# Global keys' scores moved behind two units of values, and the last expert load behind four gathers

**Profiler page.** How to read it: one execution, slowest core, us unless ns; L and a number is a source line. 1 busy time by engine, 2 the same in 40 slices (tenths; PEclk the granted TensorE clock), 3 DMA queues, 4 the chain that set the end, 5 groups by cost and what they waited for, 6 DMA issues and landing times.

```text
span 565.9 us, 10000 instructions; the slowest of 8 cores (557.5 to 565.9 us)
## 1 busy us (share of the span) xinstructions
PE 478.0 (84%) x3677; PEld 225.5 (40%) x3677; DVE 337.9 (60%) x706; ACT 278.9 (49%) x391; POOL 263.2 (47%) x289
## 2 busy tenths in 40 slices
PE   0679969998999998999999997134999999999940
PEld 0345543443344443444433344122555555555520
DVE  6287774556467773776655549780111376677684
ACT  0005216998577784777688842100222245455562
POOL 2400033768567683767587972003224355555320
PEclk9989977999999998999999999555999999999985
DMA  8799920998969492926839349937345578888674
GB/s 152 129 166 188 180 99 1 113 111 96 117 108 120 116 139 71 176 72 74 168 74 207 114 154 315 322 122 239 113 149 162 174 249 277 270 265 265 222 248 142
DMA packets 22726, 91.61 MB, mean 162 GB/s; under 512 B 3280, under 2 KB 3668, under 8 KB 20376
## 3 DMA queue, kind: packets, MB, share of 16 engines
q0 software_dynamic: 7984, 44.87, 44.3%
q1 hardware_dynamic: 12968, 39.81, 21.2%
q10 hardware_dynamic: 1728, 6.29, 3.8%
HBM read 94.38 MB, written 35.39 MB: 229 GB/s over the span
## 4 chain that ended last, share of the span: by engine, by line
PE 71%; DVE 12%; DMA 10%; ACT 3%; issue 2%; POOL 1%; SPq 0%; POOLq 0%
PE mp L985 23%; PE wb L678 10%; PE wb L753 7%; PE pv L718 7%; PE sp L704 7%; PE pv L721 5%; PE mp_t L968 3%; DMA XR<-xstd 3%; DMA RT<-rope 3%; PE wb L662 2%; DMA XB<-xfm 2%; ACT ES L1006 2%; PE pv L734 2%; DMA XG<-x1s,RI 2%; PE mp L895 1%
## 5 line engine op out<-in xcount | busy, mean ns | idle before, releaser
L592 POOL TENSOR_TENSOR ES<-ES,CB 128x256 bf16<-128x256 bf16 (+1 forms) x160 | 138.4, 883 | 125.2 <-ACT ES L1006 76.3
L1006 ACT ACTIVATE ES<-sp 128x1024 bf16<-128x1024 f32 (+2 forms) x160 | 143.1, 961 | 59.3 <-PE sp L704 59.3
L985 PE MATMUL mp<-EW,XGT 128*128 x624 | 142.3, 382 | 0.1
L1097 ACT CAST YB<-mp 128x1024 bf16<-128x1024 f32 x39 | 39.5, 1014 | 121.2 <-PE mp L985 121.2
L985 PEld LDWEIGHTS mp<-EW,XGT 128*128 128x128 bf16 x624 | 59.8, 98 | 66.0 <-issue 2.2
L612 POOL DMA_INDIRECT XG<-x1s,RI x39 | 37.0, 949 | 98.4 <-PE mp_t L968 56.4
L1582 DVE COPY XGT<-mp_t 128x1024 bf16<-128x1024 bf16 x39 | 27.0, 692 | 82.5 <-PE mp_t L968 82.4
L718 PE MATMUL pv<-ES,VB 128*64 128x512 bf16 (+2 forms) x448 | 68.8, 320 | 0.7 <-POOL ES L592 0.7
L721 PE MATMUL pv<-ES,CB 128*64 128x512 bf16 (+2 forms) x448 | 65.6, 307 | 0.0
L678 PE MATMUL wb<-XB,WQ 128*128 128x512 bf16 x256 | 61.4, 388 | 1.3 <-DVE VB L1218 1.3
L704 PE MATMUL sp<-QP,KB 64*128 64x512 bf16 (+2 forms) x448 | 54.9, 312 | 1.0 <-ACT ES L1006 0.3
(11 more groups left out here) (196 smaller groups left out, 610.2 us busy)
## 6 DMA issues: line engine op xcount, KB each, us to landing
ewb<-ewt POOLq DMA_DIRECT2D x6, 2048.0 KB, 21.8
EW<-ewb SPq DMA_DIRECT2D x6, 2048.0 KB, 17.3
ys<-YB SPq DMA_DIRECT2D x39, 256.0 KB, 3.8
XR<-xstd SPq DMA_DIRECT2D x16, 512.0 KB, 7.6
out<-ZA ACTq DMA_DIRECT2D x12, 512.0 KB, 4.5
XB<-xfm POOLq DMA_DIRECT2D x4, 1024.0 KB, 19.0
x1s<-AT SPq DMA_DIRECT2D x16, 256.0 KB, 9.3
EW<-ewt POOLq DMA_DIRECT2D x2, 2048.0 KB, 17.8
```

The costliest lines, as they stand in the source:

```text
L592: e.tensor_tensor(v, v, m, ALU.mult).then_inc(s_mask, 1)
L985: i = e.matmul(mp[a % 2][:, 512 * half:512 * (half + 1)], XGT[a % 2][:, 128 * ci:128 * (ci + 1)], EW[:, DynSlice(v + (1024 * ci + 512 * ha ...
L1006: e.activation(dst, src, AF.Exp, scale=0.125).then_inc(s_sr[n % 2], 1)
L1097: e.copy(YB[a % 2][:], mp[a % 2][:]).then_inc(s_yr, 1)
```

**Old kernel.**

- median of 3 runs: 569.53 us (569.3 to 570.55)
- profiled execution: 567.7 us
- span of the slowest core (core 1): 565.9 us
- spans of all cores: 557.5 to 565.9 us
- TensorE (PE) busy: 478.0 us, 84%
- VectorE (DVE) busy: 337.9 us, 60%
- ScalarE (ACT) busy: 278.9 us, 49%
- GpSimd (POOL) busy: 263.2 us, 47%
- load of expert 7 issued (core 1): 378.85 us
- first expert matmul (core 1): 391.72 us

**Task.**

```python
# per core: x [2048, 1024], 16 query heads, 4 key/value groups, head size 64
q, k, v = x @ Wq + bq, x @ Wk + bk, x @ Wv + bv
q, k = rope(q), rope(k)
mask = (abs(i - j) <= 256) | is_global[i] | is_global[j]
probs = softmax(q @ k.T / 8 + where(mask, 0, -inf))
x1 = layernorm(x + (probs @ v) @ Wo + bo)
logits = x1 @ gate_w.T                       # 8 experts
w, sel = top_k(logits, 2); w = softmax(w)
out = layernorm(x1 + sum_k w[k] * (x1 @ expert_w[sel[k]].T))
```

**Modification.** In steps 8, 16 and 24 the half projection now comes ahead of the global keys' scores, in TensorE's order, in VectorE's order and in the order of the work buffers. In all six steps with global keys, their scores come behind the first two units of values. The load of expert 7 also waits until the first gather into each of the four buffers has landed; SyncE's later orders, the stores of expert rows, stand behind it as before.

```diff
--- before.py
+++ after.py
@@ -205,10 +205,10 @@
         mid, end = first_half_at(i)
         if c < 3:
             turn(("q", c + 1, p))
+        if mid is not None:
+            turn(("o", mid, 0))
         if global_keys_at(i) is not None:
             turn(("egc", *global_keys_at(i)))
-        if mid is not None:
-            turn(("o", mid, 0))
         if transposes_at(i) is not None:
             turn(("t", transposes_at(i)))
         if second_half_at(i) is not None:
@@ -522,6 +522,8 @@
         converted_load(6)
 
         e.wait_ge(s_ix, 1)
+        for i in range(4):
+            e.wait_ge(s_rg[i], 16)
         converted_load(7)
         for a in range(NS):
             e.wait_ge(s_yr, a + 1)
@@ -863,12 +865,12 @@
                 scores(i + 1, 1)
             if c < 3:
                 queries(c + 1, p)
-            if global_keys_at(i) is not None:
-                global_keys(*global_keys_at(i))
             if mid is not None:
                 project(mid, 0)
             pv(i, 0)
             pv(i, 1)
+            if global_keys_at(i) is not None:
+                global_keys(*global_keys_at(i))
             if i + 1 < NSTEP:
                 scores(i + 1, 2)
             pv(i, 2)
@@ -1400,10 +1402,10 @@
                 x1_normalise(norm)
             if c < 3:
                 query_rope(c + 1, p)
+            if mid is not None:
+                projected(mid, 0)
             if global_keys_at(i) is not None:
                 global_key_mask(*global_keys_at(i))
-            if mid is not None:
-                projected(mid, 0)
             if var is not None:
                 x1_variance(var)
         gate_choice(gate_at(NSTEP - 1))
```

**Forecast.** TensorE was taken to bound the kernel, at 84% of the span. Attention 4.2 plus expert stage 4.0 gave 8.2 us off the slowest core, taken as 7.5: 562.0 us, range 559.0 to 565.5.

**Outcome.** The kernel now needs 1.1% less time.

The changed kernel takes 562.77 us (median of 4 runs, 560.63 to 563.44) against 569.76 us before (569.3 to 570.55). The ratio is 0.9892, 95% interval 0.9868 to 0.9916: faster by 1.1%.

A forecast was written before the change was run, and what follows sets the result against it.

The forecast's parts named there:

- The 0.7: Whole kernel: other cores may gain less from the gathers, so 7.5 us was taken instead of 8.2.
- The projection no longer waits for the rotated queries: Attention, second and third quarters' first steps: the half projection takes the free buffer, removing waits of 2.24 and 2.51 us.
- The global keys' scores find their buffer free: Same attention steps: rotation, some 3 us, runs behind projection and two units of values; full 4.75 us removed.
- Slow matmuls behind the gap: Third quarter's first step: eight matmuls took 3.33 us instead of 1.90; perhaps 1.4 us gained.
- Step 24 loses what the scores had hidden: Fourth quarter's first step, no queries projected: scores moved behind no longer hide a division; about 0.95 us lost.
- Later scores cost 0.3 us in the first quarter and nothing elsewhere: Other attention steps: ScalarE gets global scores later; 0.3 us lost in the first quarter, where it has little slack.
- The stated net: Attention as a whole: net gain 3.5 to 4.9 us, say 4.2.
- The gather shares the DMA engines with the 2 MB load: Expert stage start: TensorE waits 10.15 us for the first gather; holding the load back gains about 4 us.
- The late load doesn't hold up the stores enough to matter: Expert slots: the held-back load lands near 400 us, before the eighth slot needs it at about 415.
- The way to 571 us: Fourth and fifth expert slots: load over 25 us blocks stores, TensorE stalls some 10 us; slower given 0.03.

**Why the prediction was right, and where its steps were off.**

The prediction was 562.0 us, faster, in a range of 559.0 to 565.5; 562.77 was measured. The main cause of the gain is two waits of TensorE that became shorter: some 3.3 us (mean of the cores) where attention was reordered, and 3.25 us at the start of the expert slots. Either alone moves the time: with the attention part alone the ratio to the kernel before was 0.9958 (0.9939 to 0.9977), with the later load alone 0.9953 (0.9921 to 0.9985), and both together 0.9892 (0.9868 to 0.9916). Expert slots and routing took the same time within 0.03 us, so nothing was given back behind them.

The sum was read from the slowest core of the kernel before: 4.2 us for attention and 4.0 for the first gather, 8.2 in all, less 0.7 for the other cores. On that core (core 1) the touched attention steps gained 3.6 us and the gather stage 4.8, 8.5 in all; in the mean of the cores the two gained 6.6, and the metric fell by 7.0. The 0.7 was a guess in the right direction. The number came out close although one step of the sum was wrong, and in part by luck, as follows.

**The projection no longer waits for the rotated queries: right.** In steps 8 and 16 TensorE stood 2.24 and 2.51 us at the half projection, as the projected queries held its work buffer. With the other buffer it starts at once, on all eight cores.

**The global keys' scores find their buffer free: wrong.** The prediction took off the full 2.24 + 2.51 = 4.75 us, as VectorE's rotation of the queries would be done behind the projection and two units of values. The rotation ends later than the projection and two units of values, and the scores wait 0.39 and 0.66 us for it; 1.85 us is gained in each step, 3.7 in all, on a core whose clock had not fallen. With the scores right behind the projection they wait 1.38 and 1.6 us, and the steps take 10.96 and 11.03 us instead of 9.97 and 10.05: the swap gives about half and the move behind the values the other.

**Slow matmuls behind the gap: named, but booked as a perhaps.** The prediction gave "perhaps" 1.4 us for it. In step 16 of the kernel before, on core 1, TensorE stood for 2.51 us, and its eight matmuls behind that took 3.33 us instead of 1.90: they ran for the most part at the lower clock level, 1.2 GHz. The stretch from 214 to 218 us of that core, with the busy times of PE, PEld, DVE, ACT and POOL, then the granted clock (0.60 in the mean), then the DMA share and GB/s:

```profile
214.00:218.00 4.00, 3.77 (x14) 1.35 (x16) 0.91 (x3) 0.00 (x0) 0.00 (x0) 0.60 0.55 180
```

In the profile of before this came in 6 of the 16 cases (8 cores, steps 8 and 16) and was worth 0.39 us in step 8 and 0.75 us in step 16 in the mean; 1.85 + 0.39 and 1.85 + 0.75 are the 2.24 and 2.60 us that were measured. By luck this 1.1 us nearly makes up for the 1.05 us of the step above: the two steps gained 4.84 us where 4.75 was taken off. The Trainium skill ("TensorE: Matmul & The Clock Gate", Part 1, "What's actually happening") states the same two clock levels, set by how busy the engine was; the trace agrees with it in those 3.33 us against 1.90.

**Step 24 loses what the scores had hidden: right.** The prediction said 0.95 us, 1.05 was measured. There are no queries there, so the old order had nothing to gain, and the scores filled the wait for a division. With the projection first it waits 1.36 us instead of 0.39. With the old order in steps 5, 13, 21 and 24 and the new one in 8 and 16 step 24 went back from 8.59 to 7.54 us.

**Later scores cost 0.3 us in the first quarter and nothing elsewhere: half right.** Steps 5 and 6 lost 0.26 us. But steps 13 and 21 lost 0.10 us each as well, although ScalarE stood idle for 3.0 us in each before (0.8 and 0.6 in steps 5 and 6, core 1), and moving the scores behind the values cost step 24 0.19 us; why is not shown. The stated net was 3.5 to 4.9 us, about 4.2; the touched steps give 3.3 in the mean of the cores and 3.6 on core 1.

**The gather shares the DMA engines with the 2 MB load: right in kind, smaller in the mean.** About 4 us was forecast. From the first gather's issue to the first expert matmul the cores took 9.40 us in the mean and now 6.15, a gain of 3.25; the three cores that took longest (10.7 us; the forecast was read from one of them) gained 4.7 to 4.8, the others 1.9 to 3.2. The gather's rows were used 7.34 us after its issue with the whole load ahead, 3.91 with half of it, 3.50 with none. With the whole load ahead the gather was used 0.2 to 0.4 us after the load had landed, on all cores of the kernel before and of the kernel with the attention part alone.

**The late load doesn't hold up the stores enough to matter: right.** The way to 571 us was that the late load would take over 25 us and the stores behind it would hold both row buffers. It took 9.1 us on the slowest core, 8.9 to 11.0 on the seven cores where its landing is recorded. On four of eight cores ScalarE did wait 3.4 to 4.9 us for such a store, but TensorE had no wait from it, and the slots took 152.68 us against 152.65.

**What to carry to other kernels.**

Where side jobs share two buffers in turn, look at which job holds the buffer that the next one needs, and put the job whose buffer is free next and filler work behind it; but do it only in the steps that have the conflict, since the same move cost 1.05 us in a step where the old order hid another wait. A large load issued just ahead of a small transfer on which TensorE waits can hold that transfer until the load has landed (3.8 us more in the mean here); issue it once the small ones have landed, if its own deadline is far enough, and check what queues behind it. Price a change per step and per core: the slowest core here carried terms (a fallen clock, a late gather) that others did not.

**What was not expected of the hardware.**

- A gather of 256 KB whose rows come 3.5 us after its issue when alone takes until the end of a 2 MB load issued 2.16 us ahead of it: 6.2 to 8.8 us, 0.2 to 0.4 us behind the load's landing in 16 of 16 cases (the kernel before and the one with the attention part alone). The two use different queues (SyncE issues the load, GpSimd the gather), and still the first piece of the gather started only 4.1 to 5.7 us after its issue, when 103 to 125 of the load's 128 pieces had started; with no load ahead it started after 1.7 to 1.8 us. The Trainium skill ("DMA: Bandwidth & Descriptors", "Queues, rings and completion order") has each DMA engine go round between the queues that have work, but empty a whole packet of one, typically 9 to 17 descriptors, before it switches. The traces agree with it, if each recorded piece is a descriptor: 128 pieces on 16 engines are 8 for each in the mean, not more than one such packet, so a queue of its own would not let the gather pass. That this is the cause is argued, not shown: no run here varies the number of pieces.
- TensorE's clock fell behind waits of 2.24 and 2.51 us in 11 of 48 cases (the old order in three kernels, steps 8 and 16, 8 cores), costing 1.4 to 1.6 us each. Behind waits of 0.39 to 1.6 us in the same steps it fell in none of 64.
